# A bidirectional scan kernel: the chunk's output norm a phase later, its projection in four tiles, and VectorE's norm statistics and first gated product between a direct product and its scan

### What is the reference?

```python
def _mamba(x, in_proj, conv_w, conv_b, x_proj, dt_w, dt_b, A_log, Dv, out_proj):
    xi, z = split(x @ in_proj.T)                      # 256 + 256 channels
    xc = silu(causal_depthwise_conv(xi, conv_w) + conv_b)
    dt, Bm, Cm = split(xc @ x_proj.T)                 # 8, 16, 16
    delta = softplus(dt @ dt_w.T + dt_b)
    A = -exp(A_log)
    def step(h, inp):                                 # over the 250 tokens
        xt, dt_, bt, ct = inp
        dA = exp(dt_[..., None] * A)
        h = dA * h + dt_[..., None] * bt[:, None, :] * xt[..., None]
        return h, einsum('bdn,bn->bd', h, ct)
    y = (scan(step) + xc * Dv) * silu(z)
    return y @ out_proj.T

h = tok(x)                                            # (64, 250, 128)
zn = layernorm(h)
q = layernorm(0.5 * (mamba_f(zn) + flip(mamba_b(flip(zn)))) + zn) * ln_g + ln_b
h1 = h + q
out = h1 + layernorm(h1)                              # the last term is all that is left of the feed-forward block
```

### What was edited?

The output norm's scaling moves from (1, 15) to (0, 1), that is into the next chunk's first phase, and its store to (0, 3); the last but one chunk's are done after the loop. The projection goes tile by tile on TensorE at (0, 11) to (0, 14) instead of two tiles each at (0, 12) and (0, 14), and the turn of the next chunk's `z` moves from unit 13 to 12. ScalarE's copies of the projection stand behind the unit's scaled tiles. `statistics` is split in two, `statistics` (bn_stats) and `mean_var` (bn_aggr). On VectorE the statistics of the norms 0 and 1 and their means stand between a unit's `times_b` and its `scan`, the means a unit after the statistics; the first gated product stands there too, the second stays ahead of `times_b`. The statistics of the output norm stay behind the scan. `add_z` moves a unit earlier, `POW_Q` a unit later.

```diff
@@ -42,10 +42,11 @@
 CONV, GATES, XPROJ, DT, SOFTPLUS, BT, Y0, Y1, U0, U1, UT0, UT1, PARTS, GATED0, GATED1 = 0, 4, 5, 6, 7, 6, 8, 9, 8, 9, 10, 11, 7, 10, 11
 YT = (2, 3)
 
-TURN, TAIL0, TAIL1, TOKENS = (0, 13), (0, 12), (0, 14), (1, 15)
-STATS_Z, POW_Z, NORM_Z = (0, 1), (0, 3), (0, 7)
-ADD_Z, STATS_Q, POW_Q, NORM_Q = (1, 1), (1, 2), (1, 3), (1, 8)
-RESIDUAL, STATS_OUT, POW_OUT, NORM_OUT, STORE = ((1, 9), (1, 10), (1, 11)), (1, 13), (1, 14), (1, 15), (1, 15)
+TURN, TAIL, TOKENS = (0, 12), ((0, 11), (0, 12), (0, 13), (0, 14)), (1, 15)
+OUT0, OUT1 = (0, 12), (0, 14)
+STATS_Z, MEAN_Z, POW_Z, NORM_Z = (0, 1), (0, 2), (0, 3), (0, 7)
+ADD_Z, STATS_Q, MEAN_Q, POW_Q, NORM_Q = (1, 0), (1, 2), (1, 3), (1, 4), (1, 8)
+RESIDUAL, STATS_OUT, MEAN_OUT, POW_OUT, NORM_OUT, STORE = ((1, 9), (1, 10), (1, 11)), (1, 13), (1, 13), (1, 14), (0, 1), (0, 3)
 
 
 
@@ -110,9 +111,9 @@
         steps = front_jobs(m + 1) if m + 1 < PHASES else []
         steps += [(Y0, ("y", m - 1, 0)), (Y1, ("y", m - 1, 1))] if m > 0 else []
         steps += [(UT0, ("ut", m + 1, 0)), (UT1, ("ut", m + 1, 1))] if m + 1 < PHASES else []
+        steps += [(TAIL[0][1], ("tail", i - 1, 0))] if TAIL[0][0] == d and i > 0 else []
         steps += [(TURN[1], ("turn", i + 1, 0))] if TURN[0] == d and i + 1 < NCH else []
-        steps += [(TAIL0[1], ("tail", i - 1, 0))] if TAIL0[0] == d and i > 0 else []
-        steps += [(TAIL1[1], ("tail", i - 1, 1))] if TAIL1[0] == d and i > 0 else []
+        steps += [(TAIL[2][1], ("tail", i - 1, 1))] if TAIL[2][0] == d and i > 0 else []
         steps += [(TOKENS[1], ("tokens", i + 2, 0))] if TOKENS[0] == d and i + 2 < NCH else []
         jobs += [j for _, j in sorted(steps, key=lambda s: s[0])]
     return jobs + [("y", PHASES - 1, 0), ("y", PHASES - 1, 1), ("tail", NCH - 1, 0)]
@@ -319,8 +320,8 @@
             for m in range(PHASES):
                 i, d = divmod(m, 2)
                 for k in range(UNITS):
-                    if i > 0 and (d, k) == STORE:
-                        store(i - 1)
+                    if i > 1 and (d, k) == STORE:
+                        store(i - 2)
                     if k == XPROJ + 1 and m + 1 < PHASES:
                         write_c(m + 1)
                     pair = (UNITS * m + k - 3) // 2 + CRING
@@ -328,6 +329,7 @@
                         spread_c(pair)
                     if (d, k) == TOKENS and i + 3 < NCH:
                         fetch(i + 3)
+            store(NCH - 2)
             sp.wait_ge(end_out, 1)
             sp.dma_start(out_v[NCH - 1][:, 0:2], out_sb[:, 0:2]).then_inc(out_stored, 16)
             sp.wait_ge(out_ready, NCH)
@@ -439,17 +441,18 @@
                 y_skip(p, db)
                 y_turn(p, db)
 
-            def out_proj(c, part):
-
+            def out_proj(c, tile):
+
+                part, j = divmod(tile, 2)
+                if tile == 0:
+                    for n in range(4):
+                        wait_drained(pe, "y", 2 * c + n // 2, n % 2)
+                m = bank("tail", c, part)
                 for n in range(4):
-                    wait_drained(pe, "y", 2 * c + n // 2, n % 2)
-                m = bank("tail", c, part)
-                for j in range(2):
-                    at = (2 * part + j) * TP
-                    for n in range(4):
-                        mm = pe.matmul(m[0:TP, j * DM:(j + 1) * DM], yg[n // 2][:, n % 2, at:at + TP],
-                                       outw[:, n // 2, n % 2, :], start=n == 0, stop=n == 3)
-                mm.then_inc(job_filled, 1)
+                    mm = pe.matmul(m[0:TP, j * DM:(j + 1) * DM], yg[n // 2][:, n % 2, tile * TP:(tile + 1) * TP],
+                                   outw[:, n // 2, n % 2, :], start=n == 0, stop=n == 3)
+                if j == 1:
+                    mm.then_inc(job_filled, 1)
 
             def last_proj(d):
 
@@ -558,12 +561,10 @@
                             turn_u(m + 1, 0)
                         if k == UT1:
                             turn_u(m + 1, 1)
+                    if i > 0 and (d, k) in TAIL:
+                        out_proj(i - 1, TAIL.index((d, k)))
                     if i + 1 < NCH and (d, k) == TURN:
                         turn(i + 1)
-                    if i > 0 and (d, k) == TAIL0:
-                        out_proj(i - 1, 0)
-                    if i > 0 and (d, k) == TAIL1:
-                        out_proj(i - 1, 1)
                     if i + 2 < NCH and (d, k) == TOKENS:
                         tokens(i + 2)
                     if n >= LAG:
@@ -784,21 +785,22 @@
                             ut_copy(m + 1, 0)
                         if k == UT1:
                             ut_copy(m + 1, 1)
+                    for op in w_ops(W_ACT, m, k):
+                        make_w(*op)
+                    if i > 0 and (d, k) == OUT0:
+                        out_half(i - 1, 0)
                     if i + 1 < NCH and (d, k) == TURN:
                         zt_copy(i + 1)
-                    if i > 0 and (d, k) == TAIL0:
-                        out_half(i - 1, 0)
-                    if i > 0 and (d, k) == TAIL1:
+                    if i > 0 and (d, k) == OUT1:
                         out_half(i - 1, 1)
-                    for op in w_ops(W_ACT, m, k):
-                        make_w(*op)
                     if i + 2 < NCH and (d, k) == TOKENS:
                         tokens(i + 2)
                     if i > 0 and (d, k) == NORM_Q:
                         norm_q(i - 1)
-                    if i > 0 and (d, k) == NORM_OUT:
-                        norm_out(i - 1)
-
+                    if i > 1 and (d, k) == NORM_OUT:
+                        norm_out(i - 2)
+
+            norm_out(NCH - 2)
             yt_copy(PHASES - 1, 0)
             yt_copy(PHASES - 1, 1)
             act.wait_ge(out_stored, 16 * (NCH - 1))
@@ -958,6 +960,9 @@
                 for j in range(NT):
                     op = dve.bn_stats(stats[:, n, j, :], src[:, j, :])
                 op.then_inc(ln_step[n], 1)
+
+            def mean_var(n, c):
+
                 dve.wait_ge(ln_step[n], 2 * c + 1)
                 for j in range(NT):
                     op = dve.bn_aggr(meanvar[:, n, j, :], stats[:, n, j, :])
@@ -1002,6 +1007,7 @@
 
             wait_drained(dve, "tokens", 0, 0)
             statistics(0, h0[0], 0)
+            mean_var(0, 0)
             dve.wait_ge(loaded[0], LOADED[0])
             dve.tensor_copy(pick[:], eyes[:, 0:NS].unsqueeze(2).broadcast_to([K2, NS, 128])).then_inc(setup_dve, 1)
             for d in range(2):
@@ -1024,27 +1030,35 @@
                 i, d = divmod(m, 2)
                 for k in range(UNITS):
                     n = UNITS * m + k
-                    if m > 0 and k in (GATED0, GATED1):
-                        gated(m - 1, 0 if k == GATED0 else 1)
+                    if m > 0 and k == GATED1:
+                        gated(m - 1, 1)
                     if (k // 2) not in TURNED:
                         times_b(n)
-                    scan(n)
-                    if n == 1:
-                        negate_second()
+                    if m > 0 and k == GATED0:
+                        gated(m - 1, 0)
                     if i + 1 < NCH and (d, k) == STATS_Z:
                         wait_drained(dve, "tokens", i + 1, 0)
                         dve.wait_ge(z_ready, i + 1)
                         statistics(0, h0[(i + 1) % 3], i + 1)
+                    if i + 1 < NCH and (d, k) == MEAN_Z:
+                        mean_var(0, i + 1)
                     if i > 0 and (d, k) == STATS_Q:
                         dve.wait_ge(s_ready, i)
                         if i > 1:
                             dve.wait_ge(q_ready, i - 1)
                         statistics(1, s, i - 1)
+                    if i > 0 and (d, k) == MEAN_Q:
+                        mean_var(1, i - 1)
+                    scan(n)
+                    if n == 1:
+                        negate_second()
                     if i > 0 and (d, k) == STATS_OUT:
                         dve.wait_ge(h1_ready, i)
                         if i > 1:
                             dve.wait_ge(out_ready, i - 1)
                         statistics(2, s, i - 1)
+                    if i > 0 and (d, k) == MEAN_OUT:
+                        mean_var(2, i - 1)
 
             dve.wait_ge(scanned, TOTAL)
             for n in range(TOTAL - BY_DVE, TOTAL):
```

### What does the profiler show before the change?

How to read it: one execution, slowest core, us unless ns; L and a number is a source line. 1 busy time by engine, 2 the same in 40 slices (tenths; PEclk the granted TensorE clock), 3 DMA queues, 4 the chain that set the end, 5 groups by cost and what they waited for, 6 DMA issues and landing times.

```text
span 3229.9 us, 53223 instructions
## 1 busy us (share of the span) xinstructions
PE 2884.6 (89%) x18304; PEld 2191.4 (68%) x18304; DVE 3018.6 (93%) x2473; ACT 2990.8 (93%) x5626; POOL 2935.6 (91%) x1817
## 2 busy tenths in 40 slices
PE   7999889899899998998898889988998999899986
PEld 4676676666766766766667667666676676676765
DVE  5999999999999999999999999999999999999998
ACT  6999999999999999999999999999999999999995
POOL 4899999999999999999999999999999999999996
PEclk8999999999999999999999999999999999999998
DMA  3323232223223232232233232322322322223221
GB/s 90 95 78 98 93 97 92 87 83 99 92 88 95 79 99 92 92 92 89 87 93 97 86 92 84 98 92 91 93 80 94 94 93 91 92 79 98 88 87 58
DMA packets 102212, 290.52 MB, mean 90 GB/s; under 512 B 11376, under 2 KB 36155, under 8 KB 101947
## 3 DMA queue, kind: packets, MB, share of 16 engines
q1 hardware_dynamic: 101947, 287.12, 28.2%
HBM read 276.84 MB, written 10.24 MB: 89 GB/s over the span
## 4 chain that ended last, share of the span: by engine, by line
PE 46%; DVE 20%; issue 16%; ACT 13%; POOL 6%; DVEq 0%; DMA 0%; POOLq 0%; SPq 0%; ACTq 0%
PE y_ps L348 13%; DVE hc L986 9%; PE g_ps L348 8%; DVE g_ps L973 7%; ACT da L726 5%; PE m_ps L390 4%; PE m_ps L450 3%; POOL hc L874 3%; ACT w L670 3%; PE m_ps L427 3%; PE m_ps L397 3%; PE m_ps L404 3%; PE g_ps L488 2%; PE g_ps L489 2%; PE m_ps L348 2%
## 5 line engine op out<-in xcount | busy, mean ns | idle before, releaser
L874 POOL TENSOR_TENSOR hc<-hc,c_all 128x1000 f32<-128x1000 f32 x1022 | 2345.6, 2312 | 219.9 <-DVE hc L986 212.1
L986 DVE TENSOR_TENSOR_SCAN hc<-da,g_ps 128x1000 f32<-128x1000 f32 x1024 | 2245.7, 2227 | 107.0 <-PE g_ps L348 37.6
L726 ACT ACTIVATE da<-delta,a_neg 128x498 f32<-128x498 f32 x2048 | 1325.4, 699 | 5.7 <-DVE hc L986 4.9
L348 PEld LDWEIGHTS y_ps<-ident,hc 128*125 128x125 f32 x8192 | 1026.2, 191 | 242.8 <-issue 217.3
L348 PE MATMUL y_ps<-ident,hc 128*125 128x128 f32 x8192 | 1091.0, 277 | 6.1 <-POOL hc L874 6.1
L670 ACT ACTIVATE w<-ut,bt 125x256 f32<-125x256 f32 x2048 | 892.3, 497 | 0.5 <-issue 0.2
L348 PE MATMUL g_ps<-ident,w 125*128 125x125 f32 x4096 | 554.8, 280 | 249.5 <-DVE hc L986 219.9
L973 DVE TENSOR_TENSOR g_ps<-u,g_ps 128x1000 f32<-128x1000 f32 x512 | 609.2, 1190 | 80.9 <-PE g_ps L489 64.6
L348 PEld LDWEIGHTS g_ps<-ident,w 125*128 125x128 f32 x4096 | 458.0, 144 | 300.6 <-DVE hc L986 267.5
L381 PE MATMUL m_ps<-zt,convw 128*128 128x500 f32 x1024 | 474.4, 585 | 1.1 <-DVE a_neg L1017 1.1
L381 PEld LDWEIGHTS m_ps<-zt,convw 128*128 128x128 f32 x1024 | 189.5, 190 | 152.9 <-issue 123.1
(11 more groups left out here) (76 smaller groups left out, 2135.3 us busy)
## 6 DMA issues: line engine op xcount, KB each, us to landing
c_all<-c_rows SPq DMA_DIRECT2D x512, 500.0 KB, 3.6
xin<-x_t SPq DMA_DIRECT2D x32, 375.0 KB, 7.2
out<-out_sb SPq DMA_DIRECT2D x31, 250.0 KB
c_rows<-dbl SPq DMA_DIRECT2D x64, 31.2 KB, 1.6
c_all<-f_conv_w SPq DMA_DIRECT2D x1, 512.0 KB
c_all<-b_conv_w SPq DMA_DIRECT2D x1, 512.0 KB
out<-out_sb SPq DMA_DIRECT2D x2, 125.0 KB
hc<-f_in_w SPq DMA_DIRECT2D x1, 128.0 KB
```

Of the source, the lines that this page charges most:

```text
L348: return pe.matmul(dst, src, ident[0:rows, 0:rows], start=first, stop=last, is_transpose=True, skip_group_check=True)
L726: op = act.activation(states(da[n % RING])[j].rearrange("p (s t) -> p s t", s=SC)[:, :, 1:T], steps, ACT.Exp, scale=a_neg[:, p % 2, db, 2 ...
L874: pool.tensor_tensor(hc, hc, c_all[:, pair % CRING].rearrange("p n t -> p (n t)"), ALU.mult).then_inc(hc_ready, 1)
L986: dve.tensor_tensor_scan(h[n % HRING][:], da[n % RING][:], across(g_ps[n % 2]), 0.0, ALU.mult, ALU.add).then_inc(scanned, 1)
```

### How long did it take before?

| | before |
|---|---|
| time, median of 3 (lowest to highest) | 3231.66 us (3229.02 to 3232.15) |
| the profiled execution's own time, its span | 3231.94 us, 3229.9 us |
| granted TensorE clock, mean | 0.984 |
| VectorE busy | 3018.6 us (93%) |
| ScalarE busy | 2990.8 us (93%) |
| GpSimd busy | 2935.6 us (91%) |
| TensorE matmul busy | 2884.6 us (89%) |
| scans, 1024 | 2245.7 us, 2227 ns each |
| direct products, 512 | 609.2 us, 1190 ns each |

### What did the forecast say?

VectorE, 93% busy, was taken to set the pace; 1.6 us per chunk hidden, less about 0.4 at the projection and part lost before late fills, was put at net 1.2, 37 us: 3195 us, 8 in 10 between 3145 and 3236.

### Did it help?

The edit saved 1.1% of the run time.

| | before | after |
|---|---|---|
| time, median | 3231.9 us (4 runs, 3229.02 to 3233.84) | 3195.27 us (4 runs, 3194.02 to 3196.26) |
| ratio after to before | | 0.9887, 95% interval 0.987 to 0.9904 |
| span of the profiled execution | 3229.9 us | 3193.1 us |
| granted TensorE clock, mean | 0.984 | 0.981 |
| VectorE busy | 3018.6 us | 3001.1 us |

The kernel became 36.6 us faster, 1.1%. In the changed kernel the scan is L991, the direct product L978, the gated product L1004, the norm's statistics L961.

The account below looks back on a forecast made before the run.

Parts of the forecast that it names:

- the hidden gaps: On VectorE, independent operations between product and scan: six gaps per chunk at 0.23 us, with split norms 1.6 us, 50 us over 31 chunks.
- half of the hidden time before late fills: On VectorE before fills that were late already: about half of the time hidden there would be lost; no separate size given.
- the net of 1.2 us per chunk: Whole kernel: the gain left per chunk after the losses, 37 us in all.
- ScalarE's wait: ScalarE would no longer wait for the output norm's shift, 28.4 us in 20 chunks, 1.4 us per chunk.
- The bank wait: Projection's first tile on TensorE, a unit earlier, needs the bank ScalarE empties with turned u's first copy: about 0.4 us per chunk lost.
- the term that was to make the kernel slower at the worst: Bank wait delays four fills by 0.4 to 0.6 us each, 2.3 us per chunk against 1.6 gained: 3253 us; slower 0.12.

### Why was the prediction right in time, and where its sum was not?

**Time and range.** The time was forecast at 3195 us (3145 to 3236), measured 3195.27 us. That the total came out to within 1 us is luck. The sum was 50 us of gaps hidden on VectorE less 0.4 us per chunk at the projection, 37 us in all. The runs give 27 us for the moved norm, to which the sum gave no size, 31 us for the hidden gaps, and a loss of 22 us at the projection. A loss of half of the hidden time before late fills was named as well, but the net of 1.2 us per chunk is 1.6 less 0.4 and has no term for it.

**Main cause.** The change is faster because the output norm's scaling moved a phase later: this pays by itself, and only with it does VectorE's new order pay. In the kernel before, ScalarE waits at the end of a chunk for the norm's shift from GpSimd (28.4 us in 20 chunks), its convolution copies come late, TensorE's gate products wait for them (29.8 us in 23 waits), and the fill of unit (0, 6), the seventh of the chunk's first phase, then keeps VectorE waiting. With that move alone the kernel took 3204.92 us, 27 us less, and of those 23 waits one is left, at the start. On top of it VectorE's new order gives 31 us more (3173.59 us with the projection left in halves; this run also has ScalarE's copies behind the scaled tiles). The projection in tiles, with the turn of `z` a unit earlier, takes 22 us back, and that leaves 3195.27 us. The shares depend on the order in which they are taken: without VectorE's new order the tiles, the turn and the later copies cost 11 us (3216.4 us against 3204.92), and with them in place the new order gives 21 us. No run has the later copies or the turn alone. With the move undone in the changed kernel it took 3295.74 us, 64 us more than before the change.

**The hidden gaps: right per gap, too large in sum.** Six gaps of 0.23 us and a little more per norm were to give 50 us. The traces show 42 us of hidden time in the changed kernel (24.6 us less idle time ahead of scans that no other engine ended, 17.5 us of overlap). Between the kernel with the moved norm and the one with VectorE's order beside it (the projection in halves in both) 44.7 us were hidden (24.4 us of idle time, 20.3 us of overlap) and 31 us arrived: the output norm's statistics, still behind a scan, now wait 21 us for GpSimd's residual, since VectorE comes earlier, while the waits for TensorE fell by 9 us.

**The step that failed: that the parts add.** The prediction took VectorE to set the pace, counted the hidden gaps as the gain and named ScalarE's wait beside them, without a size. In fact VectorE's new order alone made the kernel slower, 3278.66 us: VectorE then outruns a ScalarE that is held up by the shift, the wait at (0, 6) grows from 32.7 to 90.8 us, and 40 to 50 us of the slow-down go with a lowered clock of TensorE, most of it behind its longer wait there. With TensorE kept busy there by a fill done twice, the same order took 3229.13 us, no different from before. The forecast that half of the hidden time before late fills would be lost was too mild: without the moved norm all of it was, though that run has the added products in it.

**The bank wait: right mechanism, mis-sized.** The first tile of the projection, a unit earlier, was to wait for the bank of the turned u's first copy and cost 0.4 us per chunk. It does: TensorE waits 2.27 us there, 62.2 us in all. The cost is 22 us, 0.7 us per chunk, mostly because in 11 chunks the clock fell behind the wait and the next scan waited about 2 us: these chunks took 1.4 us longer than the others, 15 us in all. This is the term that was to make the kernel slower at the worst, 2.3 us per chunk; in 15 of the other chunks three scans waited 0.63, 0.80 and 0.37 us, against two of 0.49 and 0.80 us in the kernel before.

### What carries over to other kernels?

Before an engine that looks like the limit is made faster, look at which engine it will outrun: here hidden time on VectorE paid 31 us with the late engine relieved and cost 47 us without. Move a wait out of an engine's in-order queue (a norm's scaling that waits for another engine's result) to where the result has long been there: of the 1.4 us per chunk that ScalarE waited, the move alone brought 0.9 us, but with VectorE's new order in place undoing it cost 100 us, 3.2 us per chunk. And do not put a job earlier than the bank that it needs is drained, however evenly it then spreads the load: here that cost 22 us.

### What did the runs show of the hardware?

A fall of TensorE's clock cost VectorE nearly as much here as the wait ahead of it. With VectorE's new order alone, TensorE waited 1.8 to 1.9 us for ScalarE's convolution copy in 23 chunks; in the four where the clock stayed at 1.00 VectorE waited 2.1 us behind it, in the 19 where it fell 3.8 us. In one of these the granted clock was 0.58 over 4 us, and eight summing products took 1.83 us instead of 1.03. With 1 us of repeated products per chunk ahead of the wait the clock stayed at 1.00 there in every chunk and the kernel was 50 us faster, so added work can pay. The Trainium skill's page "TensorE: Matmul & The Clock Gate", section "HAM oscillation — how this bites in real kernels", tells of a kernel in which TensorE's waits for DMA between its bursts bring the clock down again and again; these falls agree with it in that a wait stands ahead of each, though the waits here, 1.8 to 2.5 us, are shorter than the 3 to 5 us of its example.

The fall does not follow from a wait's length: in the changed kernel waits of 2.26 and 2.27 us at the same place were followed by 1.00 in one chunk and 0.60 in another. Nor does it need a wait. With the norm's move alone, the clock went to 0.50 in unit 7 behind 7 us in which TensorE was busy all the time, at the end with products of 8 rows; this happened 23 times in chunks 1 to 30, and VectorE waited about 1.1 us behind each. Why in some phases and not in others, these runs leave open.

On VectorE an operation that needs nothing of the one before started 0.08 to 0.09 us before that one's end, and one that had to wait for it 0.13 to 0.14 us after. The Trainium skill's page "VectorE: DVE Perf Modes", section "The DRAIN you can't avoid", says of a chain of copies that a semaphore after each costs nothing extra; in this case it differs: between a product and the scan that needs it, the wait cost 0.22 to 0.23 us each time, which another operation put between the two hid.
